# Whole-row weight transfers, halves of the B/C rounding, and a new order of calls in a Mamba-2 and FP4 feed-forward layer

## The diff under test

The transfers of w_x are cut by halves of the contraction (k) and no longer by columns; the rounding and the low part of its first 264 columns (dt, B and C) come as one call for each half; `in_bc` takes one tile at a time and waits for each half; the constants of GpSimd get names. The calls of all four programs stand in a new order, without a call added or left out beyond those splits (one `fill_in` fewer is passed between the last `in_z` and `chunk_decay(0)`, as it stands earlier).

```diff
-            sp.dma_start(wx[:, :, 0:E_BC], w_x_v[:, :, 0:E_BC]).then_inc(ld_wbc, 16)
-            sp.dma_start(wx[:, :, E_BC:], w_x_v[:, :, E_BC:]).then_inc(ld_wx, 16)
+            for k in range(KD):
+                sp.dma_start(wx[:, k, :], w_x_v[:, k, :]).then_inc(ld_wx[k], 16)
...
+            def low_bc(k):
+                pool.wait_ge(wbchi, k + 1)
+                low(pool, wx_p[:, 1, k, 0:E_BC], wx[:, k, 0:E_BC], wx_p[:, 0, k, 0:E_BC]).then_inc(wbclo, 1)
...
             rstd_norm(0, 1)
-            low_bc()
+            fill(cs_s[:, :, :].bitcast(F32), 0.0)
+            low_bc(0)
+            low_bc(1)
             low_x(0)
             low_x(1)
+            dt_plus_one()
             split_z(0)
-            dt_plus_one()
+            split_z(1)
             dt_lost()
             dt_end()
-            split_z(1)
             scale_out()
...
+            chunk_in(1)
             chunk_in(2)
-            chunk_in(1)
...
+            def round_bc(k):
+                act.wait_ge(ld_wx[k], 16)
+                act.activation(wx_p[:, 0, k, 0:E_BC], wx[:, k, 0:E_BC], ACT.Copy).then_inc(wbchi, 1)
...
+            table("natural_log_exp_and_others")
+            round_x(0)
+            round_bc(0)
             round_xn(0)
-            round_bc()
+            round_bc(1)
             round_xn(1)
-            round_x(0)
             round_x(1)
...
             chunk_decay(5)
+            table("gelu_apprx_tanh_and_others")
             keep_weights(0)
             split_x2(0)
             squares(3)
             keep_weights(1)
-            table("gelu_apprx_tanh_and_others")
             split_x2(1)
...
+            def in_bc(j, s, part):
+
                 a, b = ((0, 0), (0, 1), (1, 0))[part]
-                for j in (B_TILE, C_TILE):
-                    e0 = HEADS + j * P
-                    for k in range(KD):
-                        last = pe.matmul(...)
+                pe.wait_ge((xnhi, xnlo)[b], s + 1)
+                e0 = HEADS + j * P
+                for k in range(KD):
+                    pe.wait_ge((wbchi, wbclo)[a], k + 1)
+                    last = pe.matmul(...)
...
-            in_bc(0, 0)
-            in_bc(0, 1)
-            in_bc(1, 0)
-            in_bc(0, 2)
-            in_bc(1, 1)
-            in_bc(1, 2)
+            in_bc(B_TILE, 0, 0)
+            in_bc(B_TILE, 0, 1)
+            in_bc(B_TILE, 1, 0)
+            in_bc(C_TILE, 0, 1)
+            in_bc(B_TILE, 0, 2)
+            in_bc(B_TILE, 1, 1)
+            in_bc(B_TILE, 1, 2)
+            in_bc(C_TILE, 1, 0)
+            in_bc(C_TILE, 0, 2)
+            in_bc(C_TILE, 1, 1)
+            in_bc(C_TILE, 1, 2)
             in_dt(0)
             in_dt(1)
...
             out_proj(3)
+            turn_x2(1)
             square_sum(3)
-            turn_x2(1)
...
             convolve(0, 1)
+            convolve(0, 2)
             convolve(1, 1)
             dt_in()
-            convolve(0, 2)
...
-            dA_by_row()
             convolve(2, 3)
             convolve(3, 2)
             convolve(4, 1)
             convolve(5, 1)
+            dA_by_row()
+            convolve(4, 2)
             convolve(3, 3)
             convolve(5, 2)
-            convolve(4, 2)
+            cs_by_row()
             convolve(5, 3)
-            cs_by_row()
             convolve(4, 3)
...
+            q_to_unit(1)
             normalise(1, 0, x1)
-            q_to_unit(1)
+            moments2(1)
             residual(2)
-            moments2(1)
             gate(3)
             aggregate(1, 1)
             moments2(2)
```

More of the change, by code:

```diff
@@ L209, in mamba_ffn_layer @@
         ld_x = [sem("ld_x0"), sem("ld_x1")]
-        ld_wbc, ld_wx, ld_wz, ld_params, ld_rows = sem("ld_wbc"), sem("ld_wx"), sem("ld_wz"), sem("ld_params"), sem("ld_rows")
+        ld_wz, ld_params, ld_rows = sem("ld_wz"), sem("ld_params"), sem("ld_rows")
+        ld_wx = [sem(f"ld_wx{k}") for k in range(KD)]
         ld_wout, ld_q, stored = sem("ld_wout"), [sem("ld_up"), sem("ld_dn")], sem("stored")
@@ L368, in scale_out @@
                                    ALU.mult).then_inc(wout_ready, 1)
-            def low_bc():
-                pool.wait_ge(wbchi, 1)
-                low(pool, wx_p[:, 1, :, 0:E_BC], wx[:, :, 0:E_BC], wx_p[:, 0, :, 0:E_BC]).then_inc(wbclo, 1)
+            def low_bc(k):
+                pool.wait_ge(wbchi, k + 1)
+                low(pool, wx_p[:, 1, k, 0:E_BC], wx[:, k, 0:E_BC], wx_p[:, 0, k, 0:E_BC]).then_inc(wbclo, 1)
             def low_x(k):
@@ L380, in clamp @@
                 pool.tensor_scalar(q_c[w][:, :], q_c[w][:, :], FP4_TOP, -FP4_TOP, ALU.min, ALU.max).then_inc(q_step[w], 1)
[L382 to L395, removed]
@@ L396, in _, with identity @@
-            for below in (after, never):
-                pool.affine_select(out=below[:, :], in_=below[:, :], compare_op=ALU.is_gt, fill=0.0, base=0,
-                                   pattern=[[-1, P]], channel_multiplier=1).then_inc(const_step, 1)
-            pool.memset(cs_s[:, :, :].bitcast(F32), 0.0).then_inc(const_step, 1)
+            def identity():
+                pool.memset(ident[:, :], 0.0).then_inc(const_step, 1)
+                pool.wait_ge(const_step, 1)
+                pool.affine_select(out=ident[:, :], in_=ident[:, :], compare_op=ALU.not_equal, fill=1.0, base=0,
+                                   pattern=[[-1, P]], channel_multiplier=1).then_inc(const_step, 1)
@@ new lines, in fill, with up_to_here, from_here @@
+            def fill(t, value):
+                pool.memset(t, value).then_inc(const_step, 1)
+            def up_to_here():
+                pool.wait_ge(const_step, 9)
+                pool.affine_select(out=tri[:, :], in_=tri[:, :], compare_op=ALU.is_ge, fill=0.0, base=0,
+                                   pattern=[[1, P]], channel_multiplier=-1).then_inc(const_step, 1)
+            def from_here(t):
+                pool.affine_select(out=t, in_=t, compare_op=ALU.is_gt, fill=0.0, base=0,
+                                   pattern=[[-1, P]], channel_multiplier=1).then_inc(const_step, 1)
@@ L400, in _ @@
+            identity()
+            fill(eps[:, :], EPS)
+            fill(minus_half[:, :], -0.5)
+            fill(never[:, :], NEVER)
+            fill(tri[:, :], 1.0)
+            fill(after[:, :], 1.0)
+            fill(one[:, :], 1.0)
+            fill(dA_rows[:, :, :], 0.0)
+            up_to_here()
+            from_here(after[:, :])
+            from_here(never[:, :])
             rstd_norm(0, 0)
             rstd_norm(0, 1)
-            low_bc()
+            fill(cs_s[:, :, :].bitcast(F32), 0.0)
@@ L419, in _ @@
             rstd_gated(1)
+            chunk_in(3)
             rstd_norm(1, 0)
-            chunk_in(3)
             rstd_gated(2)
@@ L425, in _ @@
             rstd_norm(1, 2)
+            residual_bias(0)
             rstd_gated(3)
-            residual_bias(0)
             residual_bias(1)
             rstd_norm(1, 3)
+            split_low(pool, 0, 2)
+            split_low(pool, 1, 3, 0)
             residual_bias(2)
-            split_low(pool, 0, 2)
+            split_low(pool, 1, 3, 1)
             residual_bias(3)
-            split_low(pool, 1, 3, 0)
-            split_low(pool, 1, 3, 1)
         @block.scalar
@@ L528, in exp_a @@
                 act.activation(a_neg[:, :], a_exp_b[:, :], ACT.Copy, scale=-1.0).then_inc(a_ready, 1)
-            def round_bc():
-                act.wait_ge(ld_wbc, 16)
-                act.activation(wx_p[:, 0, :, 0:E_BC], wx[:, :, 0:E_BC], ACT.Copy).then_inc(wbchi, 1)
+            def round_bc(k):
+                act.wait_ge(ld_wx[k], 16)
+                act.activation(wx_p[:, 0, k, 0:E_BC], wx[:, k, 0:E_BC], ACT.Copy).then_inc(wbchi, 1)
             def round_x(k):
-                act.wait_ge(ld_wx, 16)
+                act.wait_ge(ld_wx[k], 16)
                 act.activation(wx_p[:, 0, k, E_BC:], wx[:, k, E_BC:], ACT.Copy).then_inc(wxhi, 1)
@@ L554, in round_hidden @@
                 act.activation(pair(g_h, s, p)[:, at], g_f[:, p, at], ACT.Copy).then_inc(ghi[s][p], 1)
-            nc.scalar.preload_act_table_set("natural_log_exp_and_others")
+            table("natural_log_exp_and_others")
+            round_x(0)
+            round_bc(0)
             round_xn(0)
-            round_bc()
+            round_bc(1)
             round_xn(1)
-            round_x(0)
             round_x(1)
@@ L564, in _ @@
             dt_magnitude()
+            exp_a()
             taps(2)
+            dt_log()
             taps(3)
-            dt_log()
-            exp_a()
+            taps(4)
+            taps(5)
             table("silu_and_others")
-            taps(4)
             silu_x(0)
-            taps(5)
             silu_z(0)
+            round_cs()
             silu_x(1)
             silu_x(2)
-            round_cs()
             silu_z(1)
@@ L587, in _ @@
             chunk_turned(1)
+            chunk_decay(2)
             seed(1)
             chunk_turned(2)
-            chunk_decay(2)
             squares(0)
             q_abs(1)
```

(117 more changed lines are left out.)

## The computation

```python
x = L0_attn_u                                   # (16, 256, 256)
x = x + _L0_attn_ref(_layernorm(x), W_in, conv_w, conv_b, dt_bias, A_log, D_param, rms_w, W_out)
x = x + _L0_ffn_ref(_layernorm(x), up_kernel, up_bias, down_kernel, down_bias)

# _L0_attn_ref (Mamba-2, 8 heads of 64, state 128)
zxbcdt = einsum('bld,ed->ble', u, W_in)         # z 512 | x 512, B 128, C 128 | dt 8
xBC = silu(conv_b + causal 4-tap convolution of xBC along the sequence)
dt = softplus(dt_raw + dt_bias);  dA = dt * -exp(A_log);  A_cs = cumsum(dA)
Y = sum over earlier tokens of (C . B) * exp(A_cs - A_cs') * x dt    (computed in chunks of 32)
y = Y + D * x;  yg = y * silu(z);  out = (yg * rsqrt(mean(yg^2) + eps) * rms_w) @ W_out.T
# _L0_ffn_ref: both weights quantized to FP4 with a power-of-two scale per 32 rows
out = gelu(h @ q(up) + up_bias) @ q(down) + down_bias
```

## Baseline

| | before |
|---|---|
| time, median of 3 runs | 80.37 us (80.35 to 81.17) |
| span of the profiled execution, slowest core | 78.9 us (cores 77.8 to 78.9) |
| the profiled execution's share of busy TensorE matmul / weight load | 90% / 81% |
| VectorE / ScalarE / GpSimd busy | 76% / 62% / 53% |
| granted TensorE clock | 0.9 or more of full speed in all 40 slices |
| HBM read / written | 4.63 MB / 0.52 MB |

### Profiler output for the unedited kernel

One profiled execution on the slowest core, in us unless ns is written; L12 is line 12 of the kernel. 1 busy time (PEld: TensorE's weight loads), 2 busy tenths in 40 slices (PEclk: granted clock), 3 DMA queues, 4 the chain that ended last, 5 costly groups with the idle time before them and its releaser, 6 DMA issues.

```text
span 78.9 us, 1489 instructions; the slowest of 8 cores (77.8 to 78.9 us)
## 1 busy us (share of the span) xinstructions
PE 71.4 (90%) x540; PEld 63.6 (81%) x540; DVE 60.3 (76%) x121; ACT 48.8 (62%) x96; POOL 41.7 (53%) x63
## 2 busy tenths in 40 slices
PE   2999999999399999999999999987979999999940
PEld 2999899887188888779896897985869999999930
DVE  0096532999999999899999999997897692856250
ACT  6000867369906989999983958251976997494000
POOL 5936288097854069403830399559949706306200
PEclk9999999999999999999999999999999999999999
DMA  0879999999400000000000000000000000000033
GB/s 9 264 122 244 92 145 315 328 311 368 153 7 0 0 0 0 0 0 12 0 4 0 0 0 4 0 8 0 0 0 0 0 0 8 0 0 0 0 133 132
DMA packets 3047, 5.25 MB, mean 67 GB/s; under 512 B 352, under 2 KB 2272, under 8 KB 2784
## 3 DMA queue, kind: packets, MB, share of 16 engines
q1 hardware_dynamic: 3040, 5.16, 24.6%
HBM read 4.63 MB, written 0.52 MB: 65 GB/s over the span
## 4 chain that ended last, share of the span: by engine, by line
DVE 39%; PE 29%; DMA 9%; issue 8%; ACT 7%; POOL 2%; SPq 1%; DVEq 1%; ACTq 0%
DVE xbc L1047 14%; DMA wx<-w_x 9%; DVE gmat L1037 7%; PE ps_m L858 5%; PE ps_m L692 4%; PE ps_z L844 4%; PE ps_m L844 3%; PE ps_d L788 3%; PE ps_z L858 2%; PE ps_t L844 2%; DVE yg L1067 2%; POOL rstd_y L325 2%; PE ps_d L858 2%; DVE up_c L1114 2%; DVE dn_c L1114 2%
## 5 line engine op out<-in xcount | busy, mean ns | idle before, releaser
L1047 DVE SCALAR_TENSOR_TENSOR xbc<-ps_m,params,xbc 128x510 f32<-128x510 f32 (+2 forms) x12 | 8.3, 735 | 2.5 <-ACT xbc L443 2.5
L788 PE MATMUL ps_d<-wout,yg 128*128 128x256 f32 x32 | 7.9, 391 | 0.8 <-DVE yg L1067 0.7
L629 PE MATMUL ps_d<-ident 128*128 128x128 f32 x36 | 7.1, 380 | 1.6 <-POOL minus_half L387 1.6
L629 PEld LDWEIGHTS ps_d<-ident 128*128 128x128 f32 x36 | 6.8, 292 | 1.6 <-POOL minus_half L387 1.6
L788 PEld LDWEIGHTS ps_d<-wout,yg 128*128 128x128 f32 x32 | 5.7, 189 | 2.6 <-DVE yg L1067 1.5
L257 POOL TENSOR_TENSOR g_l<-g_f,g_h 128x256 fp32r<-128x256 f32 (+1 forms) x3 | 3.1, 1060 | 6.9 <-ACT g_h L554 3.9
L320 POOL TENSOR_TENSOR xdt<-x_tok,dt 128x512 f32<-128x512 f32 x3 | 4.3, 1456 | 4.3 <-ACT x_tok L475 4.3
L774 PE MATMUL ps_z<-gmat,xdt 128*64 128x128 f32 x96 | 6.2, 276 | 0.3 <-issue 0.2
L482 ACT ACTIVATE decay<-ps_m 128x512 f32<-128x512 f32 x10 | 5.4, 596 | 1.6 <-PE ps_m L757 1.5
L325 POOL TENSOR_TENSOR rstd_y<-rstd_y,minus_half 128x1 f32<-128x1 f32 x4 | 4.1, 1034 | 4.1 <-DVE rstd_y L1072 4.0
L312 POOL TENSOR_TENSOR cs_heads<-params,cs_l 128x512 fp32r<-128x512 f32 x4 | 4.2, 1079 | 3.7 <-DVE cs_l L1021 3.7
(11 more groups left out here) (184 smaller groups left out, 240.1 us busy)
## 6 DMA issues: line engine op xcount, KB each, us to landing
up_raw<-up_q SPq DMA_DIRECT2D x1, 1024.0 KB, 14.6
dn_raw<-down_q SPq DMA_DIRECT2D x1, 1024.0 KB, 15.8
xin<-x SPq DMA_DIRECT2D x2, 256.0 KB, 3.2
wx<-w_x SPq DMA_DIRECT2D x1, 512.0 KB, 8.0
wz<-w_z SPq DMA_DIRECT2D x1, 512.0 KB, 11.8
wout<-w_out SPq DMA_DIRECT2D x1, 512.0 KB, 16.1
out<-outb SPq DMA_DIRECT2D x4, 128.0 KB, 2.1
wx<-w_x SPq DMA_DIRECT2D x1, 264.0 KB, 6.9
```

What stands on the lines that cost most here:

```text
L629: pe.matmul(bank[:, 0:P], ident[:, :], ident[:, :], start=True, stop=True)
L788: pe.matmul(ps_out, yg[:, c % 2, k * P:(k + 1) * P], wout[:, k, :], start=(k == 0), stop=(k == KI - 1))
L1047: dve.scalar_tensor_tensor(a[:, :, back:], p[:, :, 0:SEQ - back], cw[:, j, TAPS - 1 - back:TAPS - back], a[:, :, back:], ALU.mult, ALU.add ...
```

## On the chip

Slower: a run takes 2.0% more time than it did.

The changed kernel is slower: the ratio of its time to that of the kernel before is 1.020 (95% interval 1.011 to 1.030, so whether it is more or less than 2% is open). It took 81.77 to 84.39 us in four runs, median 83.11, where the kernel before had a median of 80.77 in four. The ratio goes by the fast runs alone, which for the changed kernel are 81.77 and 82.77 us, while in the two slower ones, 83.46 and 84.39 us, one or more cores had a mean granted clock under 0.98. The profiled execution took 83.46 us, with a span of 81.7 us on its slowest core, core 0; the other seven cores had 78.6 to 79.8 us, against 77.8 to 78.9 us before.

What follows compares the result with a forecast made beforehand. TensorE's wait for w_x, then VectorE's list, then TensorE's feed-forward products were taken to bound the kernel. Start +0.1, dA rows nothing and end of second stage -0.5 summed to -0.4 us: 79.9 us, range 78.7 to 81.2.

Steps and rivals of the forecast that it cites:

- What bounds: Whole kernel: TensorE's wait for the B/C columns of w_x, then VectorE's nearly gapless list, then TensorE's feed-forward products set the time.
- The start, counted as +0.1 us: Landing of w_x to tile B: 1.5 us to first product instead of 0.7, B about 1 us less; 0 to 0.4 lost.
- The dA rows, counted as nothing: VectorE's dA product, 1.24 us beside busy GpSimd: moved behind more convolutions, it may meet the wout scaling instead; counted nothing.
- The end of the second stage, counted as -0.5 us: Tile 1 statistics (0.42 us) move into VectorE's wait, its transpose ahead of a square sum: first ffn_up 0.4 to 0.6 us earlier.
- The strongest way to the other side: Start: first half lands at 9.5 us or later, VectorE's list starts over 1 us late, 81.3 us; slower overall given 0.24.

## Afterwards

### Why the prediction was wrong

The forecast was 79.9 us, a gain of half a per cent; the measured ratio was 1.020. The main cause is the new start, in which w_x lands in halves of the contraction, the roundings are halved and tile B is projected ahead of C. Put alone into the kernel before, it lengthened the median core from 78.2 to 79.2 us; with the collision below out of the way, putting the old start back shortened the median core from 78.4 to 77.65 us. The second cause is a collision of VectorE with GpSimd, worth about 1.0 us in the changed kernel, of which the kernel before already paid a part. (The median core is that of all cores which kept their clock. The changed kernel had 79.4 us.)

- **What bounds.** The prediction had the start and then VectorE's list set the end. For the loss this held: the mean first tap came 0.5 us later (13.34 against 12.85 us), the first gate (VectorE's product of y and silu(z), with which the second stage's output begins) 0.5 us more behind it, and from there to the end the two kernels differ by 0.05 us. But in the changed kernel the chain leaves VectorE at the dA rows (the steps of the decays, spread to rows) and goes over TensorE's running sums and its projection of z, 1.15 and 4.40 us, so what the dA rows lose is handed on.
- **The start, counted as +0.1 us.** This step failed. It said that a longer way from landing to first product and an earlier end of tile B nearly cancel. The way did grow as estimated, from 0.69 to 1.48 us. The gain was put at 1 us and came to 0.3: from the first product to the first tap on ScalarE took 2.7 us instead of 3.0. One part is a reading: the row of 2.91 us holds 22 products, up to the end of tile B, and not all 24, so six products leave the way to B and not eight, 0.7 us at 0.12 us each. The other part is a wait: tile B needs both halves of w_x, and the prediction looked only at the first. On core 2 the second product waited for the rounding of the second half, which ended at 10.25 us, and two fill-in products followed; the first two products and these took 0.97 us. A shorter queue on ScalarE does not mend it: with the x columns rounded last, the second half was seen to land at 9.2 to 10.3 us on six of eight cores, where the B/C columns had been there at 7.7 to 8.8 in the kernel before, and the median core stayed at 79.3 us. With the new start alone VectorE also waited for dt, whose products stand behind those of C (1.75 us after the first tap instead of 1.33).
- **The dA rows, counted as nothing.** The prediction named the collision with the scaling of w_out and gave it no price. This step failed too. In the kernel before, a subtraction (the prediction's "dA product") had lost about 1 us to GpSimd's low part of w_z (1.24 us against 0.23 alone); in the changed one the additions ahead of it lost 1.5 us to the scaling (1.74 us against 0.28) on six of eight cores, on one core the subtraction lost as much, and on one, where w_out landed late, nothing was lost. With the scaling held until the dA rows were written, the stretch from the first tap to the first gate fell from 23.2 to 22.05 us. Neither kernel had used this lever.
- **The end of the second stage, counted as -0.5 us.** This step failed as well: from the first gate to the last output the changed kernel took 40.27 to 40.44 us, the kernel before 40.24 to 40.50. The statistics of tile 1 were not on the path: before, they were complete 19.5 us after the first gate, and GpSimd, which has to take the root, was at the quantization's clamp of 1.89 us until 20.0 us. They are complete at 19.3 us now, the clamp ends at 19.9, and the normalisation of tile 1 begins at 21.4 us as it did. The first `ffn_up` did begin 0.3 us sooner (23.4 against 23.7 us after the gate), but 0.24 us of that is the transpose of tile 2, which now stands behind it, so TensorE had nothing to hand on. This is read from the traces of all eight cores and was not tested by a run.
- **The slowest core.** The strongest way to the other side was named rightly in kind (a late start, 81.3 us), but as a matter of when the first half of w_x lands, at 9.5 us or later. The late start came without that: the first rounding began at 7.9 to 8.8 us on seven cores. On core 0, where it began at 9.37 us, TensorE also stood idle for 1.49 us, after which its clock was at 0.50 from 12 to 14 us; that core ended 2.3 us behind the median one. The ratio of 1.020 does not contain such cores, as it rests on two executions whose slowest cores had kept their clock; the two longer executions, 83.46 and 84.39 us, do. That the median core lost 1.2 us and the time 1.6 us by the ratio is not explained further.

Taking out both causes gave 77.65 us for the median core, 0.5 us under the kernel before. The time of the slowest core did not gain as much: 80.22 to 81.19 us in the three executions without a core at 0.81, where the kernel before had taken 80.35 to 81.17 in three of four. On two cores of eight the old start was delayed by something else: two operations of VectorE took 2.18 us instead of 1.07 beside GpSimd's low part of the B/C columns.

### What to carry to other kernels

When a transfer is cut anew, ask for each consumer which pieces its first result needs, and price it by the landing of the last of them: halves of the contraction do not bring forward a product that sums over both. Before a short VectorE operation is moved, look what GpSimd is at in the new place; a wait that held a long, not urgent GpSimd operation until the short one was done gave 1 us here, and no cost of it was seen. A step moved into a wait is a gain only if it was the last thing that the wait's end hung on: here the statistics had already been ready before GpSimd was free. And an edit that takes a cause out of the median core may leave the slowest core where it was; look at both.

### What the runs showed of the hardware

- An addition of 64 columns on VectorE took 1.64 us instead of 0.18 beside a multiplication of 1024 columns on GpSimd, and ended with it. Two normalisations of 256 columns took 0.74 us in the kernel before, 1.07 beside a fill of GpSimd's, and 2.18 beside that fill and then a low part of 528 columns; in the last case the second one ended 0.15 us after the low part.
- TensorE's granted clock fell to 0.50 on some cores and not on others with nearly the same idle time ahead of the first product: core 5 of the changed kernel stood idle for 1.43 us and kept 1.00; core 0 stood idle for 1.49 us and fell.
- On two chips the granted clock was 0.81 from about 20 us (18.5 to 20.3 in the profiled executions) to the end on many cores. A mean clock under 0.9 came on both cores of a neighbouring pair (0 and 1, 2 and 3, and so on) in all 82 cases. Such cores took 82.8 to 85.3 us in the kernel before, where the others had a median of 78.2. What sets it off was not found.
